# Key stacks of a later attention turned by the sync engine's transposing DMA instead of TensorE

### What does this kernel compute?

```python
x = x + _L0_xattn_ref(_layernorm(x), ctx, ctx)      # A: 32 query heads, 8 key heads
x = x + _L0_ffn_ref(_layernorm(x), ...)             # B: 8 experts, top 2, and a shared one
x = x + _L1_xattn_ref(_layernorm(x), ctx, Wq, Wkv, Wout)
x = x + _L1_ffn_ref(_layernorm(x), w1, w2)          # D: ternary weights, 8-bit activations

def _L1_xattn_ref(q, latent_kv, Wq, Wkv_expand, Wout):   # C: 16 heads of 16
    k, v = jnp.split(latent_kv @ Wkv_expand.T, 2, axis=-1)
    ...
    scores = jnp.einsum('bhqd,bhkd->bhqk', qh, kh) / sqrt(16)
    attn = softmax(where(causal, scores, min))
    return einsum('bhqk,bhkd->bhqd', attn, vh) ... @ Wout.T
```

### What was edited?

K3 is gone from TensorE, ScalarE and VectorE. Behind the last load the sync engine waits for each tile's key stack and issues one transposing DMA a head, 16 a tile, from `KSC` to `KC`. C4 waits for the eight transfers of its half. The order of the parts on all engines, the banks and the fillers are new.

```diff
+KEYS_FIRST = (0, 1)
-    "K1": ..., "K2": ..., "K3.0": (0, "KC0", 1), "K3.1": (0, "KC1", 1),
+    "K1": ..., "K2": ...,
...
 FILL = """
-    K1/0:10 A3.0/0:3 C1/1:3 C3.0/1:2 C8/0:2 C9/1:3 D2.0/0:2 D1/1:3 D2.0/1:2 D3.0/0:3
+    K1/0:10 A3.0/0:3 A2.0/1:1 C1/1:5 C3.0/1:2 C8/0:2 C10/1:1 D2.0/0:2 D1/1:3 D2.0/1:2 D3.0/0:3
     """
...
             sp.dma_start(f2[:]..., a["f2T"]...).then_inc(w_in["D2"], 16)
+            sp.wait_ge(once["KSC_set"], 1)
+            for u in KEYS_FIRST:
+                sp.wait_ge(S["KSC"][u], 1)
+                for h in range(H1):
+                    sp.dma_start(KC[u][:, h, :], KSC[u][:, h, :], transpose=True).then_inc(S[f"KC{h // (H1 // 2)}"][u], 16)
...
-            def K3(s, u, j):                                  # TensorE
-                pe.wait_ge(once["KSC_set"], 1)
-                s.wait("KSC")
-                turn_heads(s, KSC[u], j * H1 // 2)
...
             def C4(s, u, j):
                 ps, full = s.fill()
                 pe.wait_ge(once["masks_set"], 2)
-                s.wait(f"KC{j}")
+                s.wait(f"KC{j}", 16 * H1 // 2)
...
-            def K3(s, u, j):                                  # ScalarE
-                ps = s.read()
-                copied(s, KC[u][:, 8 * j:8 * j + 8, :].rearrange("p h t -> p (h t)"), ps[:].bitcast(BF16), f"KC{j}")
...
-            def K3(s, u, j):                                  # VectorE
-                turned(s, KC[u], P, j, "KC")
```

Of the new orders, ScalarE's from the end of A to the middle of B, before and after:

```diff
-A5.0/1 S1.0/0 K3.0/0 B2/0 K3.1/0 S1.1/0 B3/0 B4/0 B5.1/0 S2.0/0 B1/1 B5.2/0 B2/1 S2.1/0 B3/1 B4/1
+A5.0/1 S1.0/0 B2/0 S1.1/0 B3/0 B4/0 B5.1/0 S2.0/0 B1/1 B5.2/0 S2.1/0 B2/1 B3/1 B4/1
```

More of the change, by code:

```diff
@@ L91 @@
     "tensor": """
-        K1/0@3 K2/0@1 A1.0/0@2 K2/1@0 A2.0/0@6 A2.1/0@2 A1.1/0@4 A3.0/0@7 A4.0/0@6 A2.2/0@2 A3.1/0@5 A1.0/1@4 A2.3/0@6
+        K1/0@3 K2/0@1 A1.0/0@4 K2/1@0 A2.0/0@6 A2.1/0@2 A1.1/0@4 A3.0/0@7 A2.2/0@2 A4.0/0@6 A3.1/0@5 A1.0/1@4 A2.3/0@6
         A4.1/0@2 A2.0/1@0 A2.1/1@4 A1.1/1@6 A3.2/0@3 A5.0/0@7 A3.3/0@2 A3.0/1@6 A4.2/0@0 A2.2/1@4 A4.3/0@2 A6.0/0@7
[L94 to L100, removed]
+        A3.1/1@6 A2.3/1@0 A4.0/1@4 A5.1/0@6 A4.1/1@4 A3.2/1@2 A3.3/1@0 A6.1/0@1 A4.2/1@2 A4.3/1@6 A5.0/1@1 A5.1/1@6
+        B1/0@0 A6.0/1@7 A6.1/1@2 B2/0@4 B3/0@6 B4/0@0 B5.0/0@3 B5.1/0@2 S1.0/0@6 B1/1@3 S1.1/0@5 B6.0/0@2 B5.2/0@0
+        B2/1@3 B6.1/0 B3/1@0 C1/0@7 B4/1@4 B5.0/1@1 B5.1/1@6 C2/0@2 B6.0/1@7 B5.2/1@0 S2/0@6 C3.0/0@1 B6.1/1 C4.0/0@0
+        C3.1/0@7 C1/1@3 C4.1/0@0 C5.0/0@4 C2/1@7 C6.0/0@2 C5.1/0@0 C3.0/1@6 C3.1/1@7 C6.1/0@0 C4.0/1@4 C4.1/1@6 C7.0/0@0
+        C7.1/0 C5.0/1@5 C8/0@4 C5.1/1@1 C6.0/1@2 C9/0@7 C6.1/1@0 C10/0@4 C7.0/1@2 C7.1/1 C8/1@2 C9/1@2 C10/1@7 D1/0@4
+        D2.0/0@0 D2.1/0@3 D1/1@3 D2.0/1@7 D2.1/1@0 D3.0/0@4 D3.1/0@6 D4/0@0 D3.0/1@7 D3.1/1@3 D4/1@6
         """,
@@ L103 @@
         A1h/0 K1/0 K2/0 K2/1 A1.1/0 A1h/1 A3.0/0 A4.0/0 A3.1/0 A1.0/1 A4.1/0 A1.1/1 A3.2/0 A5.0/0 A4.2/0 A4.3/0 A4.0/1
-        A5.1/0 A4.1/1 A4.2/1 A4.3/1 A5.0/1 S1.0/0 K3.0/0 B2/0 K3.1/0 S1.1/0 B3/0 B4/0 B5.1/0 S2.0/0 B1/1 B5.2/0 B2/1
-        S2.1/0 B3/1 B4/1 B5.1/1 C2/0 B5.2/1 C3.1/0 K3.0/1 C5.0/0 C2/1 C5.1/0 C6.0/0 C6.1/0 C7/0 C5.0/1 C5.1/1 C6.0/1
-        C6.1/1 C7/1 C9/1 D1/0 D2.0/0 D2.1/0 D1/1 D2.0/1 D2.1/1 D3.0/0 D3.1/0 G/0 D3.1/1
+        A5.1/0 A4.1/1 A4.2/1 A4.3/1 A5.0/1 S1.0/0 B2/0 S1.1/0 B3/0 B4/0 B5.1/0 S2.0/0 B1/1 B5.2/0 S2.1/0 B2/1 B3/1 B4/1
@@ L107 @@
+        B5.1/1 C2/0 B5.2/1 C3.1/0 C5.0/0 C2/1 C5.1/0 C6.0/0 C6.1/0 C7/0 C5.0/1 C5.1/1 C6.0/1 C6.1/1 C7/1 C9/1 D1/0
+        D2.0/0 D2.1/0 D1/1 D2.0/1 D2.1/1 D3.0/0 D3.1/0 D3.1/1 G/0
         """,
     "gpsimd": """
-        Z2/0 A0/0 Z3/0 Z1/0 Z0/0 A0/1 A2.0/0 A2.1/0 A2.2/0 KV/0 K3/0 A2.3/0 A2.0/1 A2.1/1 A2.2/1 A2.3/1 B0/0 R/0 SA1/0
-        B0/1 SQ1.0/0 SQ1.1/0 K3/1 C0/0 R/1 SA2/0 SQ2.0/0 C0/1 C4.0/0 SQ2.1/0 SQ1.2/0 C4.1/0 C4.0/1 C4.1/1 SQ2.2/0
-        SQ1.3/0 SQ2.3/0 D0/0 D0/1
+        Z2/0 A0/0 Z0/0 Z1/0 Z3/0 KV/0 A0/1 A2.0/0 A2.1/0 A2.2/0 K3/0 A2.3/0 A2.0/1 A2.1/1 A2.2/1 A2.3/1 B0/0 R/0 SA1/0
@@ L112 @@
+        B0/1 SQ1.0/0 SQ1.1/0 K3/1 C0/0 R/1 SA2/0 SQ2.0/0 C0/1 C4.0/0 SQ1.2/0 SQ2.1/0 C4.1/0 C4.0/1 C4.1/1 SQ1.3/0
+        SQ2.2/0 SQ2.3/0 D0/0 D0/1
         """,
     "vector": """
-        A0/0 Z/0 A0n/0 KS/0 A1l/0 A0/1 A1.0/0 K2/0 A2.0/0 A0n/1 A2.1/0 K2/1 A1l/1 A2.2/0 A2.3/0 A2.0/1 A2.1/1 A3.3/0
+        A0/0 Z/0 A0n/0 KS/0 A1l/0 A0/1 A1.0/0 K2/0 A2.0/0 A0n/1 A2.1/0 A1l/1 K2/1 A2.2/0 A2.3/0 A2.0/1 A2.1/1 A3.3/0
         A3.0/1 A2.2/1 A3.1/1 A2.3/1 A6.0/0 A3.2/1 A3.3/1 A6.1/0 B0/0 B0n/0 A5.1/1 B1/0 A6.0/1 A6.1/1 B2/0 B2s/0 B0/1
@@ L116 @@
         B3/0 B5.0/0 B0n/1 B4/0 S1.0/0 S1.1/0 SF1.0/0 B6/0 C0/0 B2/1 C0n/0 B2s/1 B3/1 C1/0 B5.0/1 B4/1 C2/0 C3.0/0 S2/0
-        SF1.1/0 B6/1 C0/1 C4.0/0 C0n/1 C1/1 C4.1/0 C2/1 K3.1/1 C3.0/1 C3.1/1 SF2.0/0 C4.0/1 C4.1/1 C8/0 SF1.2/0 C9/0
-        SF2.1/0 C10/0 D0/0 SF2.2/0 SF1.3/0 C8/1 D0m/0 D0n/0 SF2.3/0 C10/1 D0/1 D0m/1 D2.0/0 D2.1/0 D0n/1 D2c.0/0 D2c.1/0
-        D2.0/1 D2d.0/0 D2.1/1 D2d.1/0 D2c.0/1 D2c.1/1 D2d.0/1 D2d.1/1 D3.0/1 D4/0 D4/1
+        SF1.1/0 B6/1 C0/1 C4.0/0 C0n/1 C1/1 C4.1/0 C2/1 C3.0/1 C3.1/1 SF2.0/0 C4.0/1 C4.1/1 C8/0 SF1.2/0 C9/0 SF2.1/0
@@ L120 @@
+        C10/0 D0/0 SF2.2/0 SF1.3/0 C8/1 D0m/0 D0n/0 SF2.3/0 C10/1 D0/1 D0m/1 D2.0/0 D2.1/0 D0n/1 D2c.0/0 D2c.1/0 D2.0/1
+        D2d.0/0 D2.1/1 D2d.1/0 D2c.0/1 D2c.1/1 D2d.0/1 D2d.1/1 D3.0/1 D4/0 D4/1
         """,
@@ L656, in _ @@
             pe.wait_ge(once["idents_set"], 1)
-            walk(pe, "tensor", {"S1": S1, "S2": S2, "K1": K1_, "K2": K2, "K3": K3, "A1": A1, "A2": A2, "A3": A3, "A4": A4, "A5": A5,
+            walk(pe, "tensor", {"S1": S1, "S2": S2, "K1": K1_, "K2": K2, "A1": A1, "A2": A2, "A3": A3, "A4": A4, "A5": A5,
                                 "A6": A6, "B1": B1, "B2": B2, "B3": B3, "B4": B4, "B5": B5, "B6": B6, "C1": C1, "C2": C2, "C3": C3,
@@ L802, in _ @@
             act.wait_ge(once["idents_set"], 1)
-            walk(act, "scalar", {"S1": S1, "S2": S2,  "K1": K1_, "K2": K2, "K3": K3, "A1h": A1h, "A1": A1, "A3": A3, "A4": A4, "A5": A5,
+            walk(act, "scalar", {"S1": S1, "S2": S2,  "K1": K1_, "K2": K2, "A1h": A1h, "A1": A1, "A3": A3, "A4": A4, "A5": A5,
                                  "B1": B1, "B2": B2, "B3": B3, "B4": B4, "B5": B5, "C1": C1, "C2": C2, "C3": C3, "C5": C5, "C6": C6,
@@ L1252, in _ @@
             walk(dve, "vector", {"Z": Z, "A0": A0, "B0": B0, "C0": C0, "D0": D0, "A0n": A0n, "B0n": B0n, "C0n": C0n, "D0m": D0m, "D0n": D0n,
-                                 "KS": KS_, "A1l": A1l, "C2": C2, "K1": K1_, "K2": K2, "K3": K3, "A1": A1, "A3": A3, "A5": A5, "B1": B1, "B5": B5, "C1": C1, "C3": C3, "C5": C5,
+                                 "KS": KS_, "A1l": A1l, "C2": C2, "K1": K1_, "K2": K2, "A1": A1, "A3": A3, "A5": A5, "B1": B1, "B5": B5, "C1": C1, "C3": C3, "C5": C5,
                                  "C7": C7, "C9": C9, "D1": D1, "D3": D3, "S1": S1, "S2": S2,
```

### What does the profiler show before the change?

How to read it: one execution, slowest core, us unless ns; L and a number is a source line. 1 busy time by engine, 2 the same in 40 slices (tenths; PEclk the granted TensorE clock), 3 DMA queues, 4 the chain that set the end, 5 groups by cost and what they waited for, 6 DMA issues and landing times.

```text
span 98.2 us, 1855 instructions; the slowest of 8 cores (97.5 to 98.2 us)
## 1 busy us (share of the span) xinstructions
PE 83.2 (85%) x636; PEld 50.2 (51%) x637; DVE 74.9 (76%) x179; ACT 57.6 (59%) x93; POOL 45.6 (46%) x112
## 2 busy tenths in 40 slices
PE   1999757999999998999999999979989678496850
PEld 0344445554565434796447787557738434033620
DVE  3799999999485656946755968587868789999780
ACT  6048979898859949647045422686488415617220
POOL 6888226611300695097889208850069761500000
PEclk9999999999999999999999999999999999999999
DMA  1658998999994000000000000000000000000002
GB/s 63 115 135 151 320 239 182 248 281 306 267 278 151 12 3 0 0 0 0 0 0 7 0 0 0 0 0 0 7 0 0 7 0 0 3 0 0 0 24 83
DMA packets 7945, 7.08 MB, mean 72 GB/s; under 512 B 960, under 2 KB 7872, under 8 KB 7936
## 3 DMA queue, kind: packets, MB, share of 16 engines
q1 hardware_dynamic: 7936, 6.96, 26.7%
HBM read 6.70 MB, written 0.26 MB: 71 GB/s over the span
## 4 chain that ended last, share of the span: by engine, by line
PE 37%; DVE 17%; SPq 16%; DMA 12%; ACT 10%; issue 5%; DVEq 0%
DMA f<-in_f1T 12%; PE pair L548 8%; PE pair L518 8%; SPq L384 7%; PE pair L570 3%; PE pair L574 3%; DVE qscale L1234 3%; SPq L383 3%; ACT f1q L669 2%; PE pair L605 2%; PE pair L537 2%; ACT query_stackA L678 2%; PE pair L623 2%; DVE PA L1227 2%; PE pair L407 2%
## 5 line engine op out<-in xcount | busy, mean ns | idle before, releaser
L301 PE MATMUL pair<-onesb 128*128 128x512 bf16 x33 | 10.7, 449 | 5.0 <-POOL identb L816 2.1
L715 ACT ACTIVATE PA<-pair 128x1024 f32<-128x1024 f32 x12 | 12.1, 1024 | 2.3 <-PE pair L574 1.3
L1129 DVE TENSOR_REDUCE neg_maxA<-pair 128x8 f32<-128x1024 f32 x8 | 9.7, 1221 | 0.3 <-PE pair L469 0.2
L738 ACT ACTIVATE tB<-pair,route_half 128x128 f32<-128x128 f32 x16 | 4.6, 375 | 7.1 <-PE pair L518 7.1
L548 PE MATMUL pair<-w2T,PA 128*128 128x256 f32 x36 | 8.7, 386 | 0.0
L301 PEld LDWEIGHTS pair<-onesb 128*128 128x128 bf16 x33 | 3.1, 110 | 9.2 <-issue 4.3
L941 POOL TENSOR_TENSOR f<-f,f_scales 128x512 f32<-128x512 f32 x4 | 5.9, 1481 | 4.0 <-DVE f_scales L1104 4.0
L678 ACT ACTIVATE query_stackA<-pair 32x1024 bf16<-32x1024 bf16 (+1 forms) x5 | 5.0, 1014 | 4.5 <-PE pair L442 3.5
L518 PE MATMUL pair<-w1T,xTB 128*128 128x512 f32 x16 | 7.5, 592 | 0.0
L518 PE MATMUL pair<-w3T,xTB 128*128 128x512 f32 x16 | 7.5, 592 | 0.0
L548 PEld LDWEIGHTS pair<-w2T,PA 128*128 128x128 f32 x36 | 6.6, 190 | 1.5 <-issue 0.5
(11 more groups left out here) (204 smaller groups left out, 211.8 us busy)
## 6 DMA issues: line engine op xcount, KB each, us to landing
w1T<-in_w1T SPq DMA_DIRECT2D x1, 1024.0 KB, 8.0
w3T<-in_w3T SPq DMA_DIRECT2D x1, 1024.0 KB, 14.6
w2T<-in_w2T SPq DMA_DIRECT2D x1, 1024.0 KB, 13.4
f<-in_f1T SPq DMA_DIRECT2D x1, 1024.0 KB, 11.5
f<-in_f2T SPq DMA_DIRECT2D x1, 1024.0 KB, 10.4
x<-in_x SPq DMA_DIRECT2D x2, 128.0 KB, 2.8
WqT<-in_WqT SPq DMA_DIRECT2D x1, 256.0 KB, 9.0
WoutT<-in_WoutT SPq DMA_DIRECT2D x1, 256.0 KB, 8.4
```

The source lines that it names most:

```text
L301: nc.tensor.matmul(self.banks(part)[:, 0:BANK], onesb[:], onesb[:].unsqueeze(1).broadcast_to([P, BANK // P, P]), start=True, stop=True)
L715: op(dst[:, 8 * j:8 * (j + 1), :], ps[:].rearrange("p (h t) -> p h t", t=P), ACT.Exp, scale=scale).then_inc(S[name][s.tile], 1)
L738: ins = op(tB[u][:, (e0 + i) * HID:(e0 + i + 1) * HID], ps[:, i * HID:(i + 1) * HID], ACT.Tanh, scale=rt["half"][u][:, e0 + i:e0 + i + 1])
L1129: v.tensor_reduce(nm, ps[:].rearrange("p (h t) -> p h t", t=P), FREE, ALU.max, negate=True).then_inc(S["maxA"][u], 1)
```

### What were the times without the change?

| | |
|---|---|
| time, median of 3 runs | 100.39 us (100.08 to 101.26) |
| profiled execution | 100.02 us, span 98.2 us |
| TensorE busy | 83.2 us (85%) |
| VectorE busy | 74.9 us (76%) |
| ScalarE busy | 57.6 us (59%) |
| GpSimd busy | 45.6 us (46%) |
| chain that ended last | PE 37%, DVE 17%, SPq 16%, DMA 12%, ACT 10% |
| granted TensorE clock | 0.999, tenths of full speed 9 in all 40 slices |
| DMA | 7.08 MB, nearly all in the first third of the span |

### What was expected?

TensorE, full with the expert layer from about 28 to 59 us, then a chain of small steps over all engines bound the kernel. 100.4 - 0.4 - 0.15 - 0.15 gave about 99.7 us, range 98.4 to 101.4.

### What happened to the run time?

The edit cost 5.2% of the run time.

The changed kernel took 106.03 us, median of 4 runs (104.9 to 107.48), against 100.25 us (100.08 to 101.26) for the kernel before in the same runs: a ratio of 1.052, 95% interval 1.045 to 1.059. It is slower by 5%.

A forecast was written before the change was run, and what follows sets the result against it.

The forecast's parts named there:

- the transfers are hidden: Second tile's sixteen key transfers: estimated 9.6 us at 0.60 us each, within 24.1 us between stack complete and last heads read.
- way to be wrong: Transposing transfers at 1.7 us each: last lands near 73.2 us, 3.1 late, time 103.5; slower by over 1%: chance 0.22.
- The gain of 0.7 us: Whole kernel, 100.4 to about 99.7 us: 0.4 at the expert layer, 0.15 second tile's transposes, 0.15 more.
- 0.38 us from an idle TensorE: Expert layer: without the first tile's two ScalarE copies, only TensorE's wait of 0.38 us for VectorE's products goes.
- The second tile's transposes: Later attention: they run while TensorE would wait anyway, so removing them gains only 0.1 to 0.2 us.
- removing the copies is worth little: Three ScalarE copies of about 1.0 us and one VectorE copy of 0.7 us: little of it lies on the path.

### Why was the prediction wrong?

The forecast was 99.7 us and slightly faster; the kernel took 106.03 us against 100.25, 5.2% slower. The main cause is that the last transposed heads of the second tile arrive late. On the slowest core the last transfer lands at 72.98 us, where a core that had its keys in time started on them at 69.20, and TensorE idles for 3.59 us. Giving the last eight heads alone back to TensorE brought the kernel to 0.995 of the time before (0.989 to 1.000), and giving the first tile's sixteen back brought it to 0.999 (0.994 to 1.003). The new orders, kept but for the parts that came back, therefore do not make the loss.

**The step that failed: that the transfers are hidden.** The prediction took a plain transfer's issue of 0.60 us, sixteen of them, 9.6 us, and counted from 46.01 us, when the second tile's stack is complete, to 70.13 us, when its last heads are read. Three terms were off.
- The price: a transposing transfer of one head held the sync engine's queue for 1.23 us, twice the plain one. That alone was still below the 1.51 us a transfer that the prediction had room for.
- The start: the sync engine issues in the order of the program, and at 46 us it was still on the first tile. Those sixteen ran from 22.73 to 50.92 us, 28.2 us where 16 x 1.27 would be 20.3; the first four were issued while the big loads came in and took 12.9 us. This is the term that decides: with nothing of the first tile ahead of them, the second tile's sixteen started at 46 to 47 us and were in time at the same price.
- The landing: 2.33 us from the last issue to the data, left out of the sum.

From these, 50.96 us + 15 x 1.27 puts the last issue at 70.0 us (70.65 in the trace, where one of the sixteen took 1.77 us), and the landing makes it 72.98. The prediction named 73.2 us as its way to be wrong, but by a price of 1.7 us a transfer from 46 us on. That price did not happen, and that the two times agree is chance.

**What the price is.** It is paid by the transfer and hardly by the byte: with eight heads in one transfer, it held the queue for 1.22 to 1.36 us where no load was in the way, against eight times 1.27 us. The Trainium skill, "VectorE: DVE Perf Modes", section "The three transpose paths", gives 1309 ns for a 128x128 bf16 block by the DMA; the 1.23 us of hold here is close to it, the 2.33 us to landing is not. The Trainium skill, "DMA: Bandwidth & Descriptors", section "Rules for kernel authors", advises to coalesce small transfers and says that under 64 KB one pays mostly overhead. The traces agree: these were 32 KB at 1.23 us, and 256 KB took hardly longer. With eight heads to a transfer no core waited for the keys any more.

**What the prediction left out: the clock.** On three of the seven cores that idled for the late keys, the granted clock fell to half, 1.2 instead of 2.4 GHz. On the slowest core, after 3.59 us, TensorE came back at half, and the core then needed 2.5 us more to the end than the core that never waited. The length of the wait alone does not decide it: the clock fell after waits of 2.32, 2.90 and 3.59 us and not after one of 2.21, and in another run, with late keys too, it fell after 1.65 and not after 1.78. Putting 14 unread matmuls into the wait kept the clock at full on that core and gave back 1.8 of the 2.5 us there (29.3 us to the end, not 31.1). The kernel's time, 1.042 of before (1.033 to 1.051), is not apart from the changed kernel's 1.052 (1.045 to 1.059): the 14 matmuls also hold up the cores whose keys are in time, by 3 us, and other cores fell later. The prediction's way to be wrong, 103.5 us, priced the wait and no clock; the measured 106.03 us had both.

**The gain of 0.7 us did not come.** The prediction took 0.38 us from an idle TensorE ahead of the expert transposes. That idle stretch belongs to the slowest core of the profile before: six of the other seven run those five transposes in one piece, with ScalarE's two copies in place, as core 0 does:

```profile
36.80 0.71 PE L537 MATMUL pair<-ident,tB 128*128 128x128 f32 x5
```

With the copies gone the activation starts as its matmuls end (33.92 us against 33.88 on the core that never waited), bound by TensorE. From the first shared-expert matmul to the first score on the new keys that core took 30.0 us, as the six cores did before. The slowest core of before took 30.7 us over that stretch, and the same core takes 30.0 in the changed kernel, so the idle time did go there, but a kernel that ends with its slowest core gains nothing by it once the others stand at 30.0 us. The second tile's transposes were read rightly: where they stood, TensorE now waits 0.28 us for ScalarE. What the forecast rightly saw is that removing the copies is worth little. With the transfers in time and the old filler put back, the kernel stands at 1.007 of before (1.003 to 1.010); the next paragraph says where that goes.

**A second, smaller effect: a moved filler.** The change took three filler matmuls out of an idle stretch near 79 us. With them gone the clock fell at 80 to 90 us on 12 of 40 profiled cores, with them on 0 of 24, over several sessions and chips. It is not what made the kernel slow: with the filler put back and the transfers still late, the time was 106.23 us against 100.70. With eight heads a transfer, a core on which it fell needed 0.9 us more from its last scores on the new keys to the end (29.5 us, not 28.6). Putting the three back is no clean cure, though. In the new order they wait for a PSUM bank that the part ahead of them still holds, run behind the idle stretch instead of in it, and cost 0.63 us on a core: 29.2 to 29.5 us to the end, where the kernel before took 28.6 to 28.8 with the same filler. That is most of the 0.7% above. The rest is a later start of the expert layer, at 29.2 to 29.7 us on six of eight cores against 29.0 to 29.4 before; the new order in the first attention may be its cause, which was not tried alone. Eight heads a transfer with the moved filler took 100.11 us in its one execution without a fall; a bank for those three fillers that is free earlier was not tried, so whether this change can win is open.

### What carries over to other kernels?

Price a run of transfers from the moment the issuing queue is free, not from the moment their data are ready, and add the landing; what stands ahead in the queue, slowed by the loads before it, counts in full. Where a transfer of eight times the bytes costs hardly more, cut fewer and larger ones before moving work there. When an order or a bank changes, look again at each filler: it fills an idle stretch only if what it waits for itself is free by then. And look at an idle stretch on several cores before pricing it: the slowest core of one profile can be one of few that have it.

### What did the runs show of the hardware?

- A transposing DMA from SBUF to SBUF held the sync engine's queue for 1.20 to 1.23 us with 32 KB, and for 1.22 to 1.36 us with 256 KB once the loads were in; it landed 2.3 us and, at best, 3.2 us after its issue.
- Issued while loads were still coming in, the same 32 KB transfer held the queue for up to 5.07 us on the slowest core, and 5.68 on another.
- The clock fell on some cores and not on others after nearly the same idle time: in the changed kernel after 2.32 us on core 1, 2.90 on core 2 (1 us after its work had resumed) and 3.59 on core 4, but not after 2.21 us on core 6; with the old filler put back after 1.65 us on one core, and not after 1.78 and 2.03 on two others.
